# Both bits' values in one VectorE operation, and new instruction orders

## The diff under test

`values_by_bit` was called twice for each sequence: on VectorE for one copy of the values and on GpSimd for the other, each call with one operation for each half of the keys. Now VectorE alone makes both copies in one operation for each half, and `pv` waits for one increment and not for two. The lists of all four engines are new. In TensorE's list the eight `fill` steps that stood behind the last product now stand among the work (one at the start, two among the quads, the others behind them). A few evacuations change between ScalarE, VectorE and GpSimd.

```diff
-        def values_by_bit(engine, b, at):
+        def values_by_bit(b):
             for half, ready in enumerate((HA.v_aug_ready, HA.v_aug_rest)):
                 ts = slice(half * T // 2, (half + 1) * T // 2)
-                engine.tensor_tensor(v_aug[:, b, ts, :, at:at + DH], vd[:, b, ts].rearrange("p t (h i) -> p t h i", h=HEADS),
-                                     v_aug[:, b, ts, :, at + DH:at + DH + 1].broadcast_to((P, T // 2, HEADS, DH)), ALU.mult).then_inc(ready, 1)
+                both = v_aug[:, b, ts, :, 0:VW].rearrange("p t h (k n) -> p (t h) k n", k=2)
+                values = vd[:, b, ts].rearrange("p t (h i) -> p (t h) i", h=HEADS)
+                nc.vector.tensor_tensor(both[:, :, :, 0:DH], values.unsqueeze(2).broadcast_to((P, T // 2 * HEADS, 2, DH)),
+                                        both[:, :, :, DH:DH + 1].broadcast_to((P, T // 2 * HEADS, 2, DH)), ALU.mult).then_inc(ready, 1)
...
-                elif name == "pre_bits":
-                    b = step[1]
-
-                    pool.wait_ge(HA.ones_ready, b + 1)
-                    pool.wait_ge(HA.v_ready, 2 * (b + 1))
-                    values_by_bit(nc.gpsimd, b, DH + 1)
...
-                    pe.wait_ge(HA.v_aug_ready if kt0 < T // 2 else HA.v_aug_rest, 2 * (u.b + 1))
+                    pe.wait_ge(HA.v_aug_ready if kt0 < T // 2 else HA.v_aug_rest, u.b + 1)
...
-                    values_by_bit(nc.vector, b, 0)
+                    values_by_bit(b)
```

The ends of TensorE's list, from the last quads on:

```diff
-pv:30.1 pv:31.0 pv:31.1 c_pturn:0.0 c_turn:1 c_score:0.1 fill:3 comb:7 c_q:1 c_v:1 c_turn:2 c_pv:0.0 c_score:1.2 c_q:2
-c_pturn:0.1 c_score:1.3 c_v:2 fill:4 f_turn:F1.3 c_pv:0.1 c_pturn:1.2 c_score:2.0 f_turn:F1.4 c_score:2.1 f_k:F1.3
...
-c_pv:1.3 c_turn:3 c_pv:2.0 c_pv:2.1 c_q:3 c_v:3 c_turn:4 c_score:3.2 c_q:4 c_v:4 f_r:F2.0 c_score:4.3 c_pturn:3.2
-f_k:F2.0 f_turn:F2.1 c_pv:3.2 f_turn:F2.2 c_pturn:4.3 f_v:F2.0 f_k:F2.1 c_pv:4.3 f_k:F2.2 f_r:F2.1 f_turn:F2.3 f_r:F2.2
-f_v:F2.1 f_v:F2.2 f_turn:F2.4 f_k:F2.3 f_r:F2.3 f_k:F2.4 f_v:F2.3 f_r:F2.4 f_v:F2.4 store:4 fill:5 fill:6 fill:7 fill:8
-fill:9 fill:10 fill:11 fill:12
+evac:7 pv:30.1 pv:31.0 pv:31.1 c_score:0.1 c_turn:1 c_turn:2 comb:7 c_q:1 c_pturn:0.0 c_v:1 fill:6 c_pturn:0.1
+c_score:1.2 c_score:1.3 c_q:2 c_v:2 c_pv:0.0 f_turn:F1.3 fill:7 c_pturn:1.2 c_pv:0.1 c_score:2.0 f_k:F1.3 f_r:F1.3
+c_pv:1.2 f_turn:F1.4 store:2 f_v:F1.3 c_score:2.1 c_pturn:1.3 f_r:F1.4 f_k:F1.4 c_pv:1.3 f_v:F1.4 c_turn:3 c_pturn:2.0
+c_pturn:2.1 store:3 f_turn:F2.0 c_q:3 c_pv:2.0 c_v:3 fill:8 c_score:3.2 c_turn:4 c_pv:2.1 c_q:4 c_v:4 f_k:F2.0
+c_score:4.3 c_pturn:3.2 fill:9 f_turn:F2.1 store:4 f_r:F2.0 c_pv:3.2 f_turn:F2.2 fill:10 c_pturn:4.3 f_v:F2.0 f_k:F2.1
+c_pv:4.3 f_turn:F2.3 f_k:F2.2 fill:11 f_r:F2.1 f_v:F2.1 f_r:F2.2 f_k:F2.3 f_turn:F2.4 f_v:F2.2 f_r:F2.3 f_k:F2.4
+f_v:F2.3 f_r:F2.4 fill:12 f_v:F2.4
```

More of the change, by code:

```diff
@@ L131 @@
-c_pturn:0.1 c_score:1.3 c_v:2 fill:4 f_turn:F1.3 c_pv:0.1 c_pturn:1.2 c_score:2.0 f_turn:F1.4 c_score:2.1 f_k:F1.3
-f_r:F1.3 f_k:F1.4 c_pturn:1.3 evac:7 f_v:F1.3 f_r:F1.4 f_v:F1.4 c_pv:1.2 c_pturn:2.0 c_pturn:2.1 f_turn:F2.0 store:3
-c_pv:1.3 c_turn:3 c_pv:2.0 c_pv:2.1 c_q:3 c_v:3 c_turn:4 c_score:3.2 c_q:4 c_v:4 f_r:F2.0 c_score:4.3 c_pturn:3.2
-f_k:F2.0 f_turn:F2.1 c_pv:3.2 f_turn:F2.2 c_pturn:4.3 f_v:F2.0 f_k:F2.1 c_pv:4.3 f_k:F2.2 f_r:F2.1 f_turn:F2.3 f_r:F2.2
-f_v:F2.1 f_v:F2.2 f_turn:F2.4 f_k:F2.3 f_r:F2.3 f_k:F2.4 f_v:F2.3 f_r:F2.4 f_v:F2.4 store:4 fill:5 fill:6 fill:7 fill:8
@@ L136 @@
-fill:9 fill:10 fill:11 fill:12
+pre_norm:0 pre_xn:0 pre_norm:1 pre_turn:0 pre_xn:1 pre_proj:0 pre_sel:0 fill:0 pre_turn:1 fill:1 fill:2 fill:3
+pre_proj:1 pair:0.0 pair:0.1 pre_v:0 pre_sel:1 pre_sel:2 pre_sel:3 pre_n2:0 pair:1.0 pair:1.1 pre_turn:2 pre_long:0
+c_form pair:2.0 pre_len:0 pair:2.1 pre_v:1 pair:3.0 pre_proj:2 pair:3.1 pair:4.0 pv:0.0 pv:0.1 pv:1.0 pair:4.1 pair:5.0
+pv:1.1 pv:2.0 pv:2.1 pv:3.0 pv:3.1 pair:5.1 pair:6.0 pre_n2:1 comb:0 pair:6.1 pre_long:1 pair:7.0 pv:4.0 pv:4.1 pv:5.0
@@ new lines @@
+pair:7.1 pair:8.0 pv:5.1 pv:6.0 pv:6.1 evac:0 pair:8.1 pv:7.0 store:0 pair:9.0 pv:7.1 pair:9.1 pv:8.0 pair:10.0 pv:8.1
+pair:10.1 pv:9.0 evac:1 pair:11.0 fill:4 comb:1 pair:11.1 pre_len:1 pair:12.0 pv:9.1 pv:10.0 pair:12.1 pv:10.1
+pair:13.0 evac:2 pv:11.0 pair:13.1 pv:11.1 pair:14.0 pv:12.0 pair:14.1 comb:2 pair:15.0 pv:12.1 pair:15.1 pv:13.0
+pair:16.0 pv:13.1 pv:14.0 pair:16.1 pv:14.1 pair:17.0 pv:15.0 pair:17.1 pv:15.1 pv:16.0 pair:18.0 pair:18.1 pv:16.1
+pv:17.0 pair:19.0 comb:3 f_turn:F1.0 pair:19.1 pv:17.1 pair:20.0 pv:18.0 pv:18.1 pair:20.1 pair:21.0 pv:19.0 evac:3
@@ new lines @@
+evac:4 pv:19.1 pair:21.1 pv:20.0 pair:22.0 comb:4 f_k:F1.0 f_r:F1.0 pair:22.1 pair:23.0 pv:20.1 pv:21.0 pv:21.1
+pair:23.1 f_turn:F1.1 pair:24.0 pv:22.0 pv:22.1 pv:23.0 pair:24.1 pair:25.0 f_v:F1.0 f_k:F1.1 pair:25.1 pv:23.1 pv:24.0
+pair:26.0 fill:5 pair:26.1 f_r:F1.1 comb:5 evac:5 pair:27.0 pv:24.1 pv:25.0 pair:27.1 pair:28.0 c_turn:0 pv:25.1
+pv:26.0 pv:26.1 pair:28.1 pair:29.0 c_v:0 f_v:F1.1 c_q:0 f_turn:F1.2 pair:29.1 pair:30.0 pv:27.0 pv:27.1 pv:28.0 evac:6
+pv:28.1 pair:30.1 f_k:F1.2 f_r:F1.2 comb:6 c_score:0.0 f_v:F1.2 pair:31.0 pair:31.1 pv:29.0 pv:29.1 store:1 pv:30.0
@@ L137 @@
+c_pv:4.3 f_turn:F2.3 f_k:F2.2 fill:11 f_r:F2.1 f_v:F2.1 f_r:F2.2 f_k:F2.3 f_turn:F2.4 f_v:F2.2 f_r:F2.3 f_k:F2.4
+f_v:F2.3 f_r:F2.4 fill:12 f_v:F2.4
 """
 VECTOR_ORDER = """
-pre_norm:0 pre_xn:0 pre_norm:1 pre_turn:0 pre_xn:1 pre_proj:0 pre_turn:1 hash_sums pre_sel:0 pre_norm:2 pre_proj:1
-pre_v:0 pre_dot:0 pre_xn:2 pre_sel:1 pre_n2:0 hash_weights pre_sel:2 pre_long:0 pre_turn:2 c_form pre_len:0 pre_bits:0
-pre_sel:3 pre_proj:2 pre_v:1 evac:0 comb:0 fold comb_total:0 pre_n2:1 pre_dot:1 comb_rec:0 comb_ctx:0 evac:1 pre_long:1
@@ L143 @@
[L143 to L157, removed]
+pre_norm:0 pre_xn:0 pre_norm:1 pre_turn:0 pre_xn:1 pre_proj:0 hash_sums pre_turn:1 pre_sel:0 pre_norm:2 pre_proj:1
@@ new lines @@
+pre_v:0 hash_weights pre_xn:2 pre_sel:1 pre_dot:0 pre_sel:2 pre_n2:0 pre_sel:3 pre_long:0 pre_turn:2 pre_len:0 c_form
+pre_bits:0 pre_v:1 pre_proj:2 evac:0 pre_n2:1 pre_long:1 comb:0 comb_total:0 comb_rec:0 comb_ctx:0 fold evac:1
+comb_add:0 comb:1 comb_total:1 comb_rec:1 comb_ctx:1 comb_add:1 evac:2 pre_len:1 comb:2 f_norm:F1.0 pre_dot:1
+pre_bits:1 evac:3 f_aggr:F1.0 f_xn:F1.0 xt:F1.0 f_step:F1.0 f_mix:F1.0 comb_total:2 comb_rec:2 comb_ctx:2 comb_add:2
+comb:3 comb_total:3 evac:4 comb_rec:3 comb_ctx:3 comb_add:3 comb:4 f_norm:F1.1 f_aggr:F1.1 relu:F1.0 f_xn:F1.1 xt:F1.1
@@ new lines @@
+comb_total:4 f_step:F1.1 sq:F1.0 f_mix:F1.1 comb_rec:4 f_v:F1.0 relu:F1.1 add:F1.0 sq:F1.1 c_norm:0 comb_ctx:4 evac:5
+c_aggr:0 comb_add:4 comb:5 c_xn:0 comb_total:5 comb_rec:5 comb_ctx:5 comb_add:5 f_norm:F1.2 f_aggr:F1.2 cx:0 f_xn:F1.2
+cv:0 f_v:F1.1 add:F1.1 c_norm:1 xt:F1.2 c_aggr:1 f_step:F1.2 f_mix:F1.2 evac:6 c_xn:1 sq:F1.2 comb:6 f_v:F1.2
+comb_total:6 add:F1.2 c_norm:2 c_aggr:2 c_bias:0 comb_rec:6 c_score:0.0 comb_ctx:6 c_xn:2 evac:7 comb_add:6 c_score:0.1
+comb:7 comb_total:7 c_rec:0.0 comb_rec:7 c_rec:0.1 comb_ctx:7 c_bias:1 comb_add:7 f_norm:F1.3 f_norm:F1.4 f_aggr:F1.3
@@ new lines @@
+c_score:1.2 f_xn:F1.3 c_score:1.3 f_step:F1.3 f_aggr:F1.4 f_mix:F1.3 c_pv:0.0 c_bias:2 c_rec:1.2 f_xn:F1.4 c_pv:0.1
+c_score:2.0 f_norm:F2.0 f_v:F1.3 f_aggr:F2.0 add:F1.3 c_rec:1.3 c_norm:3 c_rec:2.0 c_aggr:3 c_pv:1.2 c_score:2.1 c_xn:3
+f_xn:F2.0 c_pv:1.3 f_v:F1.4 c_rec:2.1 f_norm:F2.1 c_norm:4 c_aggr:4 f_step:F2.0 f_aggr:F2.1 c_pv:2.0 c_bias:3 c_xn:4
+c_score:3.2 f_mix:F2.0 c_pv:2.1 f_xn:F2.1 f_norm:F2.2 c_bias:4 f_aggr:F2.2 c_score:4.3 c_rec:3.2 f_xn:F2.2 f_step:F2.1
+c_pv:3.2 f_norm:F2.3 c_rec:4.3 f_aggr:F2.3 f_mix:F2.1 f_step:F2.2 f_xn:F2.3 f_mix:F2.2 c_pv:4.3 f_norm:F2.4 f_step:F2.3
@@ L158 @@
+f_aggr:F2.4 f_v:F2.0 f_mix:F2.3 f_xn:F2.4 add:F2.0 f_v:F2.1 add:F2.1 f_v:F2.2 add:F2.2 f_v:F2.3 add:F2.3 f_v:F2.4
+add:F2.4
 """
@@ L161 @@
 pre_norm:0 pre_xn:0 pre_norm:1 pre_turn:0 pre_xn:1 pre_proj:0 pre_sq:0 pre_sel:0 pre_proj:1 pair:0.0 pre_sq:1 pre_v:0
-pre_sel:1 pair:0.1 pre_sel:2 pair:1.0 pair:1.1 pair:2.0 pair:2.1 pre_sel:3 pair:3.0 pair:3.1 pre_proj:2 pair:4.0
-pair:4.1 pre_sq:2 pair:5.0 pair:5.1 pair:6.0 pair:6.1 pair:7.0 pre_v:1 pair:7.1 pair:8.0 pair:8.1 pair:9.0 pair:9.1
+pre_sel:1 pair:0.1 pre_sel:2 pre_sel:3 pair:1.0 pair:1.1 pair:2.0 pair:2.1 pair:3.0 pair:3.1 pair:4.0 pre_proj:2
+pair:4.1 pair:5.0 pre_sq:2 pre_v:1 pair:5.1 pair:6.0 pair:6.1 pair:7.0 pair:7.1 pair:8.0 pair:8.1 pair:9.0 pair:9.1
@@ L164 @@
 pair:10.0 pair:10.1 pair:11.0 pair:11.1 pair:12.0 pair:12.1 pair:13.0 pair:13.1 pair:14.0 pair:14.1 pair:15.0 pair:15.1
 pair:16.0 pair:16.1 pair:17.0 pair:17.1 pair:18.0 pair:18.1 pair:19.0 pair:19.1 pair:20.0 pair:20.1 pair:21.0 pair:21.1
-pair:22.0 pair:22.1 pair:23.0 f_r:F1.0 pair:23.1 pair:24.0 pair:24.1 pair:25.0 pair:25.1 sq:F1.1 f_r:F1.1 pair:26.0
-pair:26.1 pair:27.0 pair:27.1 pair:28.0 pair:28.1 pair:29.0 cv:0 pair:29.1 pair:30.0 f_r:F1.2 pair:30.1 pair:31.0
-pair:31.1 c_score:0.0 cx:1 c_score:0.1 cq:1 cv:1 cx:2 cq:2 pt:0.1 c_score:1.2 cv:2 xt:F1.3 pt:1.2 xt:F1.4 c_score:1.3
```

(15 more changed lines are left out.)

## The computation

```python
# x: (16, 512, 128); attention with 16 heads of 8, queries = keys
qk, v = ln(x) @ qk_w.T + qk_b, ln(x) @ v_w.T + v_b
hq = Q @ hash_a >= 0            # one bit for each query and head
hk = P @ hash_a >= 0            # one bit for each key and head
scores = qkh @ qkh.T / sqrt(8) + where(hq == hk, 0, -10000)
x = x + softmax(scores) @ vh
x = x + ffn(ln(x))              # token shift, sigmoid gate, relu squared
x = x + causal_attention(ln(x)) # one head of 128
x = x + ffn(ln(x))
```

## Baseline

| | before |
|---|---|
| median of 3 runs | 120.08 us (119.95 to 120.56) |
| profiled execution | 120.23 us, span of its slowest core 118.3 us (cores 116.4 to 118.3) |
| TensorE products busy | 111.0 us, 94% of the span |
| VectorE busy | 84.1 us, 71% |
| ScalarE busy | 88.4 us, 75%; 61.2 us of it in the 64 exponentials |
| GpSimd busy | 24.9 us, 21% |

### Profiler output for the unedited kernel

The page is one execution under the profiler, slowest core; times in us unless marked ns, Lnnn a source line. Parts: engine busy times, 40 slices in busy tenths (PEclk is TensorE's granted clock), DMA queues, the critical chain, the costliest instruction groups (busy, mean ns, idle before and its releaser), DMA issues.

```text
span 118.3 us, 3198 instructions; the slowest of 8 cores (116.4 to 118.3 us)
## 1 busy us (share of the span) xinstructions
PE 111.0 (94%) x1116; PEld 62.3 (53%) x1116; DVE 84.1 (71%) x340; ACT 88.4 (75%) x152; POOL 24.9 (21%) x40
## 2 busy tenths in 40 slices
PE   5999999999999999799997999999999998999980
PEld 2345762643633433343353364474577896678740
DVE  2657998522096298777177896979799999998940
ACT  4224995999999998799986898799466883595610
POOL 4263301800000004200060204002203164243300
PEclk9999995999999999999999999999999999999999
DMA  2791611063730000000000000000000000000140
GB/s 64 190 176 67 220 48 51 0 222 86 184 90 3 6 0 0 6 0 0 6 0 0 3 6 0 6 0 0 6 0 0 0 3 6 3 0 0 47 136 14
DMA packets 4852, 4.86 MB, mean 41 GB/s; under 512 B 480, under 2 KB 4576, under 8 KB 4832
## 3 DMA queue, kind: packets, MB, share of 16 engines
q1 hardware_dynamic: 4832, 4.62, 14.4%
HBM read 2.78 MB, written 1.84 MB: 39 GB/s over the span
## 4 chain that ended last, share of the span: by engine, by line
issue 38%; PE 31%; DVE 16%; POOL 6%; ACT 4%; DMA 2%; DVEq 0%; POOLq 0%
PE banks L787 4%; DVE xn L608 4%; PE banks L680 3%; PE banks L768 3%; POOL v_aug L616 3%; ACT e_buf L1031 3%; PE banks L696 2%; POOL rstd L601 2%; PE banks L817 2%; PE banks L832 2%; PE banks L839 2%; PE banks L891 2%; DMA x_all<-x 2%; DVE prob L1315 2%; DVE stats L1056 2%
## 5 line engine op out<-in xcount | busy, mean ns | idle before, releaser
L1031 ACT ACTIVATE e_buf<-banks 128x1024 f32<-128x1024 f32 x64 | 61.2, 1042 | 6.8 <-PE banks L768 6.5
L787 PE MATMUL banks<-e_buf,v_aug 128*32 128x256 f32 x512 | 34.9, 386 | 0.0
L601 POOL TENSOR_TENSOR rstd<-mean_var,minus_half 128x2 f32<-128x2 f32 (+2 forms) x18 | 12.5, 693 | 77.1 <-DVE mean_var L1063 77.1
L768 PE MATMUL banks<-q,k 32*128 32x256 f16 x256 | 21.4, 277 | 0.4 <-ACT e_buf L1031 0.3
L787 PEld LDWEIGHTS banks<-e_buf,v_aug 128*32 128x32 f32 x512 | 13.0, 109 | 12.5 <-issue 6.7
L768 PEld LDWEIGHTS banks<-q,k 32*128 32x128 f16 x256 | 6.9, 93 | 18.4 <-ACT e_buf L1031 10.9
L608 DVE TENSOR_SCALAR xn<-x_all,mean_var,rstd 128x128 f32<-128x128 f32 x32 | 12.6, 430 | 3.5 <-POOL rstd L601 3.5
L680 PE MATMUL banks<-ident,xn 128*128 128x128 f32 x32 | 7.4, 307 | 2.3 <-DVE xn L608 1.5
L1214 DVE COPY u_sb<-banks 128x512 f32<-128x512 f32 x8 | 5.4, 679 | 5.6 <-PE banks L787 5.6
L1056 DVE BATCH_NORM_STATS2 stats<-x_all 128x6 f32<-128x128 f32 x32 | 7.8, 283 | 1.1 <-DMA x_all<-x 0.9
L680 PEld LDWEIGHTS banks<-ident,xn 128*128 128x128 f32 x32 | 4.0, 150 | 5.5 <-issue 3.3
(11 more groups left out here) (151 smaller groups left out, 179.0 us busy)
## 6 DMA issues: line engine op xcount, KB each, us to landing
k<-halves_dram SPq DMA_DIRECT2D x5, 128.0 KB, 3.0
q<-halves_dram SPq DMA_DIRECT2D x5, 128.0 KB, 3.1
halves_dram<-hi SPq DMA_DIRECT2D x2, 256.0 KB, 2.3
halves_dram<-lo SPq DMA_DIRECT2D x2, 256.0 KB, 2.7
rest_in<-w_rest SPq DMA_DIRECT2D x1, 448.5 KB, 6.1
out<-x_all SPq DMA_DIRECT2D x3, 128.0 KB, 2.0
x_all<-x SPq DMA_DIRECT2D x2, 128.0 KB, 2.8
x_all<-x SPq DMA_DIRECT2D x1, 256.0 KB, 5.2
```

The costliest lines, as they stand in the source:

```text
L601: nc.gpsimd.tensor_tensor(rstd[:, N.i, b, tiles], mean_var[:, N.i, b, tiles, 1], minus_half[:, 0:len(ts)], ALU.pow).then_inc(N.pow_ready, 1)
L768: last = nc.tensor.matmul(s_buf[pair][:, h, r * u.width:(r + 1) * u.width], k16[own, u.b, q, (kt0 + r) * P:(kt0 + r + 1) * P], q16[own, u. ...
L787: last = nc.tensor.matmul(to[32 * h:32 * h + 32, at * u.width:(at + 1) * u.width], v_aug[:, u.b, kt, q * HQ + h, :], e_buf[:, n % E_BUFS, ...
L1031: nc.scalar.activation(e_buf[:, n % E_BUFS, 2 * pair:2 * pair + 2, :], s_buf[pair], ACT.Exp, scale=SCALE_A / SPLIT ** 2).then_inc(HA.exp_d ...
```

## Measured

The edit cost 1.6% of the run time.

The changed kernel takes 122.2 us (median of 4 runs, 121.49 to 122.49) against 120.02 us of the kernel before, a ratio of 1.0164 with a 95% interval of 1.0118 to 1.0211: slower by about 2 us, where 119.8 us was forecast.

A forecast was written before the change was run, and what follows sets the result against it. TensorE with ScalarE was taken as the bound where the values are made, TensorE and VectorE as nearly full behind the quads. Operation 0, fills + 0.8, evacuations - 0.3, idle time - 0.8 on 120.1 gave 119.8 us, between 118.4 and 121.4.

The forecast's parts named there:

- The wide operation: Where the values are made: one VectorE operation of 512 elements was estimated at some 0.71 us, four at 2.8 us.
- engines with room: From 20 to 40 us: VectorE (3.6 and 5.4 us of ten) and GpSimd (3.0 and nothing) were said to have room.
- counted as 0 us, at most -0.3: Effect on kernel time of moving both value copies to VectorE, any extra waits being hidden by six buffers of exponentials.
- the new orders: Engine lists behind the quads, said to make the time: fills cost 0.8 us, evacuations win 0.3 and fewer idle times 0.8.
- Seven fills behind the quads: Fills now among real work behind the quads: about 0.8 us lost if half of them fall into waits of TensorE.
- fewer waits: Behind the quads: moved evacuations take about 0.3 us off VectorE; less idle time of ScalarE and TensorE wins 0.8 us.
- the net of -0.3 us: Behind the quads: sum of + 0.8 for fills, - 0.3 for evacuations and - 0.8 for idle time won.
- The strongest way to the other side: To the kernel's end: TensorE sets the pace, all seven fills lie on its path, orders win nothing else; +1.5, 121.6 us.

## Looking back

### Why the prediction was wrong

The prediction was 119.8 us, between 118.4 and 121.4; measured were 122.2 us, 1.0164 times the kernel before. The main cause of the outcome is GpSimd's place in time. With its value steps gone and its list reordered, its memset of the pads and its bias add ran from 12.3 to 16.0 us, beside VectorE operations that then took 2.05 us instead of 1.11 and 1.24 us instead of 0.23; TensorE stood idle 2.07 us for VectorE's reduction of the key norms, its clock was granted at 0.50 from 20 to 25 us (core 5), and the last exponential started 3.3 us later there. With the new lists kept, and only GpSimd's two operations taken out of VectorE's way (the memset early, the bias add behind the wide operations), the kernel took 119.94 us, 0.9943 times the kernel before (0.9902 to 0.9985, from six of ten executions). With GpSimd left where it was and TensorE merely given eight products of zeros in its wait, it took 119.77 us, 0.9992 times (0.9960 to 1.0023). So most of the harm comes through the fallen clock: with the clock held, the last exponential of core 5 started at 82.6 us, where it was 84.8 in the changed kernel, 81.8 with GpSimd out of the way and 81.5 in the kernel before.

Point by point:

- The wide operation was put at some 0.71 us: right. It took 0.684 to 0.697 us where nothing stood beside it, and in the kernel before, with the bias add held back until both were done, the operation alone gave a ratio of 0.9998.
- The new operation was said to act on engines with room and counted as 0 us, at most -0.3, and the new orders were priced only behind the quads: this is the step that failed. It looked at the stretch from 20 to 40 us, where GpSimd's value steps stood, took their removal as relief alone, and put the start of the new lists, where the memset moved from 8.2 to 12.3 us, at nothing without a reason. An engine that works through a list in order runs its next step when the one ahead of it goes: in the kernel before with the new operation alone, the bias add moved from 21.0 to 12.9 us, doubled the time of four normalizations (2.07 for 1.11 us), and the kernel took 1.0141 times as long (1.0095 to 1.0186). VectorE had no room there: in the kernel before it was busy 9.01 us of the ten from 10 to 20 (window of its slowest core, with the busy us of TensorE, its weight loads, VectorE, ScalarE and GpSimd, then TensorE's clock):

```profile
10.00:20.00 10.00, 9.97 (x67) 6.05 (x65) 9.01 (x47) 8.55 (x14) 1.01 (x1) 0.87 0.29 95
```

- The clock was not in the sum at all. The page before showed 0.9 or more in all slices of its slowest core but one, and that one, with 0.5, lay at 18 to 21 us; the prediction never asked what would follow if TensorE were made to wait 2 us in the start. Eight products of zeros in that wait took the changed kernel from 122.2 to 119.77 us.
- Seven fills behind the quads were to cost 0.8 us, and fewer waits to bring 1.1: the net of -0.3 us was too careful for that stretch. From the last exponential's start to the end, core 5 took 33.8 us against 35.2, with the seven fills in it. Neither term was measured by itself, so how they share the 1.4 us is open. With GpSimd's operations out of the way the whole kernel gained 0.6%, about 0.7 us, by the ratio, and 0.1 us by the medians (119.94 against 120.06).
- The strongest way to the other side was given as 121.6 us by the fills on TensorE's path. It was near in size and wrong in place, so its nearness was luck: with all fills in and the clock held, the kernel took 0.9992 times the kernel before.

On the collision, the Trainium skill, in SBUF — State Buffer (Who interferes with whom), says that VectorE and GpSimd share one pair of ports as an exclusive lock, which the one that comes first holds for the whole instruction while the other waits, and that it concerns VectorE operations in a 2-port mode, or with two inputs in SBUF if GpSimd's operation reads SBUF. The traces agree: the VectorE operation of 0.23 us that began beside the bias add ended at 16.08 us, 0.09 us after it, and two wide operations with two inputs each took 2.38 us beside the bias add against 1.30 without.

The Trainium skill, in TensorE: Matmul & The Clock Gate (What's actually happening), says that TensorE's clock is gated to 1.2 GHz when the engine has been idle and to 2.4 GHz when it has been busy. The trace agrees in direction: 0.50 of full speed was granted behind the stretch in which TensorE had been busy 2.93 us of five, and 1.0 where the wait was filled with products of zeros.

### What to carry to other kernels

When a step is taken off an engine, read what stands behind it in that engine's list and where it will now run; GpSimd's next operation on a large tile can double the time of VectorE's, and removing work can so make another engine late. Hold such an operation back until the busy stretch is over, and with a wait on the operation that it would collide with, not on one ahead of it. Where TensorE must wait in the middle of dense work, look at the granted clock behind the wait: eight products of zeros in it took this kernel from 122.2 to 119.77 us. They do not undo the lateness itself: the last exponential still started 1.1 us later than in the kernel before.

### What the runs showed of the hardware

- A GpSimd memset of 1792 elements (1.60 us), which reads nothing, stretched four VectorE normalizations of 128 elements from 1.11 to between 2.05 and 2.18 us, as much as a bias add that reads two tiles (2.06 us).
- The clock also fell where TensorE's longest wait was shorter, but not on every core: with the start of GpSimd's list put back the wait was 1.05 us, and from 20 to 25 us the clock was 0.55 to 0.76 in the mean on four cores (0.72 on core 5) and 1.00 on the four others. With 2.07 us in the changed kernel all eight fell, to between 0.50 and 0.66.
- With VectorE equally late, the kernel took 122.2 us with TensorE idle in its wait and 119.77 us with TensorE busy in it.
- Which VectorE operation is hit differed between cores of one execution: where the bias add began just ahead of a comparison of 64 elements (12.63 and 12.68 us), that took 1.27 us instead of 0.19, and the four normalizations behind it 1.11; where it began just ahead of the normalizations (12.85 and 12.99 us), they took 2.07.
